# Dealing 137 dense steps anew among the stages of a two-part graph network on one core

**Profile.** How to read it: one execution, slowest core, us unless ns; L and a number is a source line. 1 busy time by engine, 2 the same in 40 slices (tenths; PEclk the granted TensorE clock), 3 DMA queues, 4 the chain that set the end, 5 groups by cost and what they waited for, 6 DMA issues and landing times. The chain is left out here.

```text
span 1516.9 us, 20385 instructions
## 1 busy us (share of the span) xinstructions
PE 1208.3 (80%) x5864; PEld 785.9 (52%) x5864; DVE 977.6 (64%) x2579; ACT 726.8 (48%) x2002; POOL 862.7 (57%) x803
## 2 busy tenths in 40 slices
PE   0449989539888999999999799999999878629860
PEld 0035555315554566666656556565655666518650
DVE  2964554305445479999999666656665579879860
ACT  0116655406444577777788623333332559713331
POOL 0777777777777777777500477700000377705775
PEclk9979999859999999999999899999999879859995
DMA  4345687516775546787875322212221224202321
GB/s 110 97 140 144 206 165 174 132 40 193 221 212 179 154 146 203 210 209 228 225 211 159 103 73 67 75 54 62 58 62 50 75 79 120 86 27 85 99 69 35
DMA packets 188204, 191.06 MB, mean 126 GB/s; under 512 B 27165, under 2 KB 149159, under 8 KB 187854
## 3 DMA queue, kind: packets, MB, share of 16 engines
q1 hardware_dynamic: 159398, 165.59, 38.1%
q0 software_dynamic: 25184, 21.18, 5.6%
q10 hardware_dynamic: 3512, 2.99, 0.9%
HBM read 141.98 MB, written 65.39 MB: 137 GB/s over the span
## 5 line engine op out<-in xcount | busy, mean ns | idle before, releaser
L504 POOL DMA_INDIRECT G<-l_d,slot_i x98 | 100.1, 1021 | 237.2 <-issue 237.2
L698 PE MATMUL BK<-CBM,V 128*128 128x512 f32 (+1 forms) x400 | 183.4, 602 | 0.0
L504 POOL DMA_INDIRECT G<-y_d,slot_i x98 | 105.7, 1079 | 134.1 <-issue 134.1
L1180 DVE TENSOR_TENSOR CBM<-CBM,EW 128x2048 f32<-128x2048 f32 (+1 forms) x50 | 112.4, 2249 | 101.5 <-ACT EW L890 88.5
L690 PE MATMUL BK<-CBM,V 128*128 128x512 f32 (+1 forms) x400 | 172.6, 584 | 0.0
L832 ACT ACTIVATE m<-BK 128x3 f32<-128x3 f32 x131 | 22.2, 169 | 309.6 <-PE BK L627 309.5
L622 PEld LDWEIGHTS BK<-KC,pT 128*128 128x128 f32 x782 | 107.0, 198 | 103.1 <-issue 101.6
L1139 DVE TENSOR_TENSOR var<-BK,m 128x3 f32<-128x3 f32 x131 | 20.7, 158 | 206.6 <-ACT m L832 206.4
L622 PE MATMUL BK<-KC,pT 128*128 128x129 f32 x782 | 117.7, 288 | 39.7 <-DVE Z L1157 38.5
L564 POOL DMA_INDIRECT out<-CBM,lead_i x98 | 98.9, 1010 | 82.8 <-ACT CBM L992 53.2
L1199 DVE SCALAR_TENSOR_TENSOR CBM<-TYP,EW 128x512 f32<-128x512 uint8 (+1 forms) x200 | 122.7, 676 | 21.4 <-PE BK L690 20.5
(11 more groups left out here) (300 smaller groups left out, 2671.4 us busy)
## 6 DMA issues: line engine op xcount, KB each, us to landing
CBM<-cb_d SPq DMA_DIRECT2D x48, 1024.0 KB
XB<-in_x SPq DMA_DIRECT2D x130, 192.0 KB
out<-Z SPq DMA_DIRECT2D x130, 192.0 KB
xs_d<-G SPq DMA_DIRECT2D x24, 256.0 KB, 7.6
hT_d<-EW SPq DMA_DIRECT2D x24, 256.0 KB, 2.8
h_d<-EW SPq DMA_DIRECT2D x24, 256.0 KB
EW<-hT_d SPq DMA_DIRECT2D x24, 256.0 KB, 3.5
EW<-xs_d SPq DMA_DIRECT2D x24, 256.0 KB, 7.4
```

The costliest lines, as they stand in the source:

```text
L504: g_.indirect_dma_start(out=to[:, t, :], out_offset=None, in_=table, in_offset=bass.IndirectOffsetOnAxis(ap=idx[:, t:t + 1], axis=0), boun ...
L698: last = nc.tensor.matmul(u, V[l][:, b * D:(b + 1) * D], cb[:, b, :], start=False, stop=(b == B - 1))
L1180: nc.vector.tensor_tensor(cb, cb, bc_mid(XT[n % 2][:, 0:c], B), ALU.mult).then_inc(coefs_applied, 1)
```

**Starting point.**

| | before |
|---|---|
| time, median (range) | 1518.49 us (1510.98 to 1520.58) |
| profiled execution, its span | 1518.63 us, 1516.9 us |
| TensorE busy | 1208.3 us (80%) |
| VectorE busy | 977.6 us (64%) |
| GpSimd busy | 862.7 us (57%) |
| ScalarE busy | 726.8 us (48%) |
| mean granted clock | 0.932 |

**Task.**

```
x   = layernorm(x + L0(x))          # embedding, then 2 relational layers:
  h = x @ W_emb + b_emb
  for l in 0, 1:
    W[r] = sum_b w_coe[l,r,b] * bases[l,b]                    # 8 relations, 4 bases
    agg  = segment_sum((h @ W[etype])[src] * norm, dst)
    h    = relu(batchnorm(agg + h @ self_loop[l]))
x   = layernorm(x + L1(x))          # relational layer, then attention of 4 heads:
  h = sum_r mean_of_relation_r(x[src]) @ Wr[r] + x @ root + bias1     # 8 relations, 20 bases
  xl = h @ gat_w ; a = leaky_relu(a_src[src] + a_dst[dst])    # edges and self loops
  out = segment_sum(xl[src] * softmax_over_dst(a), dst) + gat_bias
```

**Modification.** Only the table that deals the dense steps, and the place of the "relations" item (the products of the third layer's relation weights), are changed. Every dense step is still done, in the same order.

| dense steps in | before | after |
|---|---|---|
| first layer, steps -1 to 10 | 24 | 36 |
| first layer, "relations" | 1 (at step 2) | 0 (at step 5) |
| first layer, steps 11 to 25 | 18 | 17 |
| between first and second layer | 8 | 13 |
| second layer | 37 | 14 |
| between second and third layer | 2 | 2 |
| third layer | 14 | 22 |
| beside the attention's gathers | 33 | 33 |

```diff
--- before.py
+++ after.py
@@ -240,7 +240,7 @@
                 if l:
                     items.append(("between", l, 0, take(DENSE["between"][l])))
                 for s in range(-1, NG[l] + (2 if l == 1 else 1)):
-                    if l == 0 and s == 2:
+                    if l == 0 and s == 5:
                         items.append(("relations", l, s, take(DENSE["relations"])))
                     n = DENSE[l](s)
                     items.append(("step", l, s, take(n)))
@@ -250,7 +250,7 @@
                 items.append(("scores", 3, g, rest[k[0]:k[1]]))
             return items
 
-        DENSE = {0: lambda s: 2 if s < HALF - 1 else 1, "relations": 1, "between": (0, 8, 2), 1: lambda s: 1 + int(s % 3 == 0), 2: lambda s: int(s % 2 != 0)}
+        DENSE = {0: lambda s: 3 if s < 12 else 1, "relations": 0, "between": (0, 13, 2), 1: lambda s: int(s % 2 == 0), 2: lambda s: int(s % 6 != 0)}
         ITEMS = schedule()
 
         def sub(k, o):
```

**Estimate beforehand.** The prediction took the kernel as a chain of stages, each with its own limit: VectorE full in the second layer, TensorE in the third. Terms -4 + 20 - 62 + 29 = -17 us, a few more for the clock: 1497 us, range 1481 to 1511.

**Effect.** New time over old: 1.0052, so slower.

The changed kernel takes 1526.42 us (median of 20 runs, 1519.70 to 1533.46) against 1518.12 us (20 runs, 1510.98 to 1520.96): a ratio of 1.0052, with a 95% interval of 1.0040 to 1.0065. It is slower by half a per cent, where 1.4% faster was forecast.

The account below looks back on a forecast made before the run.

Parts of the forecast that it names:

- a hole in the first layer: First layer, 300 to 340 us: TensorE busy 11.2 of 40 us; with the stretch before, about 36 us empty.
- The third layer's cost: Third layer: eight more dense steps on a full TensorE, 3.6 us each, +29 us.
- -62 us: Second layer: 23 dense steps fewer on a full VectorE, 2.7 us each with its idle time.
- GpSimd's gathers, 213 us in all: Second layer: the remaining work, some 250 us, was to stay above these gathers.
- five more steps ahead of the layer: Between first and second layer: five more dense steps run almost alone, 4 us each, +20 us; the gathers stay ahead.
- the two terms: Between the layers +20 us for five more steps, and second layer -62 us for 23 fewer.
- Eleven more steps: First layer, before the thirteenth group's gathers: at about 3.8 us of TensorE each, some 40 us, roughly the gap; cost 0.
- the rest of the layer to gain 4: First layer after the gap: one dense step fewer, -4 us.
- GpSimd's first gather behind the hole: First layer: the thirteenth group's gathers issue only at 316.7 us, after the scatters, and that time does not move.
- The forecast's way to slower: First half overruns by 25 us, second layer gives back only 40: 1538 us; slower by over 1% had chance 0.06.
- its 3.6 us per step: Third layer: price of each of eight added dense steps, with TensorE busy 39.5 of 40 us.
- The few microseconds that the clock was to give on top: First layer's gap: the clock, 0.52 there, stays up, saving a few us beyond the -17 us sum.

Follow-up runs that it names:

- the first layer's part alone: Against the kernel before: first layer dealt as in the change, eight steps between layers and 14 in the third as before, 27 in the second; 1505.04 us, ratio 0.9912.

**Why the prediction was wrong.**

**The main cause.** The change filled a hole in the first layer, and then spent what that freed. Of the 23 dense steps taken out of the second layer, eight went into the third, where TensorE is full: they cost 29.1 us there (338.9 instead of 309.8 us between its first and last group). Put back into the second layer they cost 11. With these eight left in the second layer, and all else as changed, the kernel took 1502.7 us instead of 1526.4, 1.1% below the kernel before. The traces show 17.8 of these 24 us; where the rest lies is open. The third layer's cost was forecast at +29, so the forecast failed elsewhere.

**Why the second layer gave back too little.** The forecast took 23 steps at 2.7 us each out of it, -62 us, and held that GpSimd's gathers, 213 us in all, stay below what is left of the layer, some 250 us. That is the step that failed. The totals hide that the two halves differ: between the gathers of groups 0 to 12 GpSimd also issues look-ups, four per group: each fetches the slot numbers by which the gathers of the group twelve later find their rows. The timeline of GpSimd in the changed kernel (start, us, instruction, idle before):

```profile
643.50 1.00 POOL L504 DMA_INDIRECT G<-h_d,slot_i  x1 [0.30 <-issue]
644.80 1.00 POOL L529 DMA_INDIRECT slot_i<-sm_d,src_i  x1 [0.30 <-issue]
646.10 1.00 POOL L529 DMA_INDIRECT slot_i<-sm_d,src_i  x1 [0.30 <-issue]
647.40 1.00 POOL L529 DMA_INDIRECT slot_i<-sm_d,src_i  x1 [0.30 <-issue]
648.70 1.00 POOL L529 DMA_INDIRECT slot_i<-sm_d,src_i  x1 [0.30 <-issue]
650.00 0.99 POOL L504 DMA_INDIRECT G<-h_d,slot_i  x1 [0.30 <-issue]
651.30 2.88 POOL L504 DMA_INDIRECT G<-h_d,slot_i  x1 [0.30 <-issue]
654.48 0.99 POOL L504 DMA_INDIRECT G<-h_d,slot_i  x1 [0.30 <-issue]
655.78 1.00 POOL L504 DMA_INDIRECT G<-h_d,slot_i  x1 [0.31 <-issue]
```

An issue takes 1.30 us from one to the next, eight of them 10.4, and an issue like that at 651.3 takes 2 us more. From the last gather of group 0 (538.5) to that of group 12 (680.6) it is 142 us, 11.8 per group. VectorE and TensorE, with half a dense step per group, need 8.8 us per group once the look-ups are over (105.5 us from group 12 to group 24). The Trainium skill, in "GPSIMD Engine Reference", section "Key points", names GpSimd as the only option for indirect and gather DMAs. In this trace all 98 gathers of the layer and the 50 look-ups between them are issued by it, in the order of its program; no run here tries another engine.

The products on the rows of group 12, the thirteenth, began at 699.5 to 705.2 us in all six kernels that keep the look-ups in that place, whether the layer had begun at 570 or at 589 and with 14 or 37 dense steps in it. In three of them GpSimd set this time: TensorE waited for gathers, 6.6 us in the changed kernel, 10.1 with the first layer's part alone, 19.3 in one that is otherwise as changed but has eight steps between the layers as before. The other three (0.5 us of waits or none) reached nearly the same time by their own pace; as far as the runs show, that is chance. Moved behind the gathers, the look-ups let group 12 begin at 690.6 instead of 703.6 in the changed kernel, of which 7.4 us arose between the end of the first layer and there, and, in the kernel with eight steps between the layers, at 678.8 instead of 701.8 (17.3 of it there), with TensorE's waits for gathers gone from 19.3 us to none. (These two kernels give the groups 12 to 24 the rows of other groups, so they measure the wait and are no repair.) Before the change the second layer's own work happened to keep about GpSimd's pace: 11.1 us per group against 11.6, and 0.5 us of waits. It looked bound by VectorE alone; GpSimd stood right behind.

With five more steps ahead of the layer, at a forecast +20, the two terms were forecast at -42 us from the end of the first layer to the start of the third, and came to -30.5. Of the 11.5 us that are missing, moving the look-ups gave back 6.8 (317.5 instead of 324.3 us). The rest is a price: with eight steps between the layers as before and the look-ups behind, 18 steps fewer in the second layer made this stretch some 42 us shorter than before the change, 2.4 us each and not 2.7.

**Between the layers.** Five more steps were priced at +20 and the second layer began 19.8 us later, 2.7 of which came from the first layer. But by group 12 the delay was gone: with eight steps there again the kernel had the same ratio to the kernel before, 1.0051 against 1.0052. The cost was real where it was looked for, and the place was free because of the same limit.

**The first layer.** Eleven more steps were to fit the hole, and the rest of the layer to gain 4; it ended 2.7 us later. (GpSimd's first gather behind the hole, taken as fixed, even came 6 us earlier.) A dense step there costs 3.6 us (19.7 against 16.2 per group), so eleven take 39 of the 44.7 us that the hole adds to one group. But just ahead of where the hole was the delay had grown to 52.4 us (337.9 against 285.5 at group 10), more than the hole takes up. The largest single part beyond the 39 is one group, at 211 us, that took 26.6 instead of 19.7. There TensorE waited 3.4 us for a load of x, and from 205 to 210 us the granted clock was 0.60. That the scatters and the third dense step held the load up is not shown: the DMA share from 180 to 220 us was 0.80 before the change too, at 165 GB/s, and 0.81 at 130 GB/s after it. Timeline of TensorE in the changed kernel:

```profile
203.10 0.91 PE L622 MATMUL BK<-KC,pT 128*128 128x129 f32 x6 [1.30 <-DVE Z L1157]
203.84 0.73 PE L627 MATMUL BK<-KC,p 128*128 128x1 f32 x6
207.93 0.90 PE L636 MATMUL BK<-ident,XB 128*128 128x128 f32 x3 [3.36 <-DMA XB<-in_x]
211.32 0.60 PE L706 MATMUL BK<-B,ones 3*128 3x512 bf16 x1
```

The forecast's way to slower was that transfers hold up the eleven steps and the first half overruns by 25 us; the overrun came, at a few microseconds. (The terms of that case, 25 - 4 + 20 - 40 + 29, make +30, some 1548 us and not the 1538 stated.) The first layer's part done alone made the kernel faster, 1505.0 us; together with the two others it brought nothing in the median, for with the first layer as before and the others as changed the kernel took 1524.6.

**The third layer** was priced right: +29 forecast, +29.1 measured. In part that is luck: the forecast's rows do not give its 3.6 us per step, and a lone step in every second group costs 2.2 us; it is the steps in neighbouring groups that bring the mean to 3.6.

**The sum.** Forecast -4, -42 and +29; measured +2.7, -30.5 and +29.1, so +1.3 in the trace instead of -17. The rest up to the median's +8.3 is not located: the profiled execution is the fastest of the twenty. The few microseconds that the clock was to give on top do not show as a gain of their own: the granted clock rose from 0.52 to 0.96 from 300 to 340 us, and fell from 1.00 to 0.96 from 660 to 700 us.

**What to carry to other kernels.**

Before work is taken out of a stage, ask which engine comes next behind the one that is full, and ask it group by group and not by the stage's total: here 213 us of issues against 250 us of work hid a half in which GpSimd needs 11.8 us per group and the others about 9. Work to be moved should go only where something waits anyway, and be taken only from where it is the limit; each of the moves has its own sum, and the one that loses (eight steps into a full stage) can eat the one that gains. A stage that waits for late data can also be entered later at almost no cost: the five steps ahead of it were nearly free.

**What the runs showed of the hardware that was not expected.**

An indirect DMA, 1.0 us of GpSimd as a rule, takes up to 2.9 us now and then: in the changed kernel 12 of the 97 between 538 and 681 us took over 1.5 us, which brought the pace of this stretch from 10.4 to 11.8 us per group of eight. In the 294 issued after 824 us, with a DMA share of 0.26 to 0.31 in their three stretches (0.49 to 0.78 in the four of 40 us from 545 to 705), none took more than 1.52 us; the cause was not tested. And the price of a dense step on a full TensorE depends on its neighbours: in the third layer a group took 11.99 us with none, 14.14 with one in every second group, but 14.89 when one followed in each, so that the eight added ones cost 3.6 us each although a lone one costs 2.2. Why was not looked into; the granted clock there (1060 to 1100 us) was 1.00 before and after.
